# Branch convolution: each batch's pixels loaded and released in two halves of the row

**Trace summary.** One profiled execution on the slowest core, in us unless ns is written; L12 is line 12 of the kernel. 1 busy time (PEld: TensorE's weight loads), 2 busy tenths in 40 slices (PEclk: granted clock), 3 DMA queues, 4 the chain that ended last, 5 costly groups with the idle time before them and its releaser, 6 DMA issues. The chain is left out here.

```text
span 7060.4 us, 79453 instructions
## 1 busy us (share of the span) xinstructions
PE 5485.1 (78%) x25018; PEld 2278.4 (32%) x25018; DVE 5504.1 (78%) x4277; ACT 3112.5 (44%) x3615; POOL 317.6 (4%) x492
## 2 busy tenths in 40 slices
PE   0999999799998677466665677769957887995887
PEld 0333333343333377333333222222212222221222
DVE  6333333799999799889897566659989995998998
ACT  0222222111121298345552000028867775886776
POOL 0111110000000000111211000000000000000000
PEclk9999999899999878678787777779978888997888
DMA  7566555899999999498886999956657774665775
GB/s 307 176 195 195 180 186 187 234 276 271 273 273 272 246 268 234 96 231 221 235 227 180 247 268 264 261 170 244 248 224 253 266 254 146 249 247 216 263 267 210
DMA packets 1168790, 1634.67 MB, mean 232 GB/s; under 512 B 80645, under 2 KB 901574, under 8 KB 1138886
## 3 DMA queue, kind: packets, MB, share of 16 engines
q1 hardware_dynamic: 830405, 1352.75, 62.8%
q10 hardware_dynamic: 314880, 201.39, 10.1%
q0 software_dynamic: 23424, 79.66, 4.5%
HBM read 975.88 MB, written 657.67 MB: 231 GB/s over the span
## 5 line engine op out<-in xcount | busy, mean ns | idle before, releaser
L509 PE MATMUL dw_p<-dw_it,dw_tt 128*128 128x512 f32 x2304 | 1027.9, 607 | 119.5 <-DVE dw_tt L425 81.7
L548 DVE SCALAR_TENSOR_TENSOR dw_vo<-dw_vi,keep_wv,dw_vo 128x2048 f32<-128x2048 f32 x384 | 903.1, 2352 | 13.6
L874 PE MATMUL bc_p<-bc_z,bc_wc 128*32 128x256 f32 x9216 | 570.6, 413 | 346.3 <-DVE bc_z L916 346.3
L321 PE MATMUL pw_p<-pw_xh,pw_wlo 128*112 128x512 f32 x1536 | 693.8, 601 | 182.9 <-POOL pw_xh L275 182.9
L916 DVE STREAM_TRANSPOSE bc_z<-bc_xp 96x1536 f32<-96x1536 f32 (+1 forms) x256 | 718.9, 2907 | 93.6 <-DMA bc_xp<-d 93.5
L1125 PE MATMUL ap_p<-ap_vt,ap_pw 96*96 96x512 f32 x1024 | 595.8, 748 | 181.2 <-DMA ap_xt<-in_x 177.8
L509 PEld LDWEIGHTS dw_p<-dw_it,dw_tt 128*128 128x128 f32 x2304 | 442.8, 194 | 704.7 <-issue 675.0
L526 ACT ACTIVATE dw_ot<-dw_p 128x512 f32<-128x512 f32 x384 | 215.8, 599 | 931.4 <-PE dw_p L509 662.6
L376 DVE COPY pw_ut<-pw_p 112x512 f32<-112x512 f32 x384 | 247.2, 686 | 379.6 <-PE pw_p L327 377.5
L874 PEld LDWEIGHTS bc_p<-bc_z,bc_wc 128*32 128x32 f32 x9216 | 320.6, 119 | 596.4 <-issue 431.6
L321 PEld LDWEIGHTS pw_p<-pw_xh,pw_wlo 128*112 128x112 f32 x1536 | 262.0, 177 | 607.1 <-issue 533.0
(11 more groups left out here) (317 smaller groups left out, 8827.8 us busy)
## 6 DMA issues: line engine op xcount, KB each, us to landing
u<-pw_ut SPq DMA_DIRECT2D x64, 2240.0 KB, 12.7
dw_it<-u SPq DMA_DIRECT2D x192, 512.0 KB, 10.7
d<-dw_ot ACTq DMA_DIRECT2D x192, 512.0 KB, 12.1
gr_qk<-d SPq DMA_DIRECT2D x128, 768.0 KB, 9.1
bb_d<-wb_bb SPq DMA_DIRECT2D x64, 1536.0 KB, 5.2
wf_bb<-bb_d SPq DMA_DIRECT2D x64, 1536.0 KB, 7.7
bc_xp<-d SPq DMA_DIRECT2D x216, 288.0 KB, 10.0
bc_xp<-d POOLq DMA_DIRECT2D x192, 288.0 KB, 9.1
```

The source lines that it names most:

```text
L321: mm(pt[m % NBANK][e][:, :], wlo[:, wm], xh[:, h, 2 * e, cols], start=True, stop=False, skip_group_check=True)
L509: mm = nc.tensor.matmul(po[c][:, :].rearrange("p (b w) -> p b w", b=B), tt[:, h, 3 * c + dx, 0:H], it[:, h, B * c:B * (c + 1), dx:dx + W], ...
L548: nc.vector.scalar_tensor_tensor(vo[:, h], src, w, vo[:, h], ALU.mult, ALU.add).then_inc(tapped, 1)
L874: mm = nc.tensor.matmul(po[q % NBANK][32 * c4:32 * c4 + 32, :, :], wc[:, c, dx, :, :].rearrange("p j r -> p (j r)"), z[:, h, c, :, dx:dx + ...
```

**Old kernel.**

| what | value |
|---|---|
| median of 3 runs | 7065.79 us (7042.19 to 7067.03) |
| profiled execution | 7062.04 us, span 7060.4 us |
| DVE busy over the span | 5504.1 us, 78% |
| PE busy over the span | 5485.1 us, 78% |
| loop of the branch stage | 2945.5 to 3854 us of the span |

**Computes.**

```
f_all = qkv.reshape(b, hw, 3 * heads, cpg).transpose(0, 2, 1, 3)
f9 = jnp.einsum('bgnc,og->bonc', f_all, fc_w[:, :, 0, 0, 0]) + fc_b[None, :, None, None]
f_conv = f9.transpose(0, 3, 1, 2).reshape(b, 9 * cpg, h, w)
out_conv = _conv3d(f_conv[:, :, None], dep_w, groups=cpg, pad=1)[:, :, 0] + dep_b[None, :, None, None]
...
attn = jnp.where(ranks < dynamic_k, attn, -jnp.inf)
```

**Patch.** Each load of a batch becomes two, one for the pixel pieces 0 and 1 of the row and one for the pieces 2 and 3. Every DMA of a load moves half the bytes, and there are twice as many. DVE waits for a half, turns its two pieces and counts up `turned`; the queues wait for the turning of the same half of the buffer, two batches before. The semaphores for loads become 4 each in place of 2, and the waits on `turned` count halves. The number, size and order of the transposes is the same, and PE still waits for a whole pair.

```diff
@@ -746,21 +746,22 @@
-        def load(queue, i, b, pieces, sem):
+        def load(queue, i, b, half, pieces, sem):
+            ks = slice(half * NW // 2, (half + 1) * NW // 2)
             for quad, slot, r, g0, n in pieces:
                 row = d[b, bass.ds((ROUT * i + r) * ROW, ROW)].rearrange("(k w n) -> w k n", k=NW, w=S)
-                queue.dma_start(xp[S * quad:S * quad + S, b % 2, :, slot:slot + n, :].rearrange("p k s c -> p k (s c)"),
-                                row[:, :, g0 * CPG:(g0 + n) * CPG]).then_inc(sem[b % 2], 16)
+                queue.dma_start(xp[S * quad:S * quad + S, b % 2, ks, slot:slot + n, :].rearrange("p k s c -> p k (s c)"),
+                                row[:, ks, g0 * CPG:(g0 + n) * CPG]).then_inc(sem[2 * (b % 2) + half], 16)
 
         def loads(queue, pieces, sem, edge, each=None):
             def block(i, at_edge):
-                for b in range(B):
+                for b, half in itertools.product(range(B), range(2)):
                     if not (isinstance(i, int) and i == 0 and b < 2):
-                        queue.wait_ge(turned, B * i + b - 1)
+                        queue.wait_ge(turned, 2 * (B * i + b) + half - 3)
                         own_wait(queue, passed)
-                    load(queue, i, b, pieces, sem)
+                    load(queue, i, b, half, pieces, sem)
                     if edge and at_edge:
-                        load(queue, i, b, EDGE_PIECES, e_loaded)
+                        load(queue, i, b, half, EDGE_PIECES, e_loaded)
@@ -865,7 +866,7 @@
-                    pe.wait_ge(turned, B * i + 2 * h + 2)
+                    pe.wait_ge(turned, 2 * B * i + 4 * h + 4)
@@ -905,14 +906,14 @@
-                for b in (2 * h, 2 * h + 1):
-                    dve.wait_ge(p_loaded[b % 2], 16 * NL * (2 * i + b // 2 + 1))
-                    dve.wait_ge(u_loaded[b % 2], 16 * NL * (2 * i + b // 2 + 1))
+                for b, half in itertools.product((2 * h, 2 * h + 1), range(2)):
+                    dve.wait_ge(p_loaded[2 * (b % 2) + half], 16 * NL * (2 * i + b // 2 + 1))
+                    dve.wait_ge(u_loaded[2 * (b % 2) + half], 16 * NL * (2 * i + b // 2 + 1))
                     if edge:
-                        dve.wait_ge(e_loaded[b % 2], 32 * (2 * min(i, 2) + b // 2 + 1))
+                        dve.wait_ge(e_loaded[2 * (b % 2) + half], 32 * (2 * min(i, 2) + b // 2 + 1))
                     else:
                         dve.wait_ge(copied, 4 * i + 2 * h - 6)
-                    for k in range(NW):
+                    for k in range(half * NW // 2, (half + 1) * NW // 2):
                         last = nc.vector.transpose(z[rows, h, :, b % 2, 1 + S * k:1 + S * k + S],
                                                    xp[rows, b % 2, k, :, :].rearrange("p s c -> p c s"))
                     last.then_inc(turned, 1)
```

More of the change, by code:

```diff
@@ L737, in branch_conv @@
             st.sem, ("wl", "consts", "spread", "rprod", "rmade", "flagged", "al", "cmp", "rank_stored"))
-        p_loaded = [st.sem(f"p_loaded{h}") for h in range(2)]
-        e_loaded = [st.sem(f"e_loaded{h}") for h in range(2)]
-        u_loaded = [st.sem(f"u_loaded{h}") for h in range(2)]
+        p_loaded = [st.sem(f"p_loaded{h}") for h in range(4)]
+        e_loaded = [st.sem(f"e_loaded{h}") for h in range(4)]
+        u_loaded = [st.sem(f"u_loaded{h}") for h in range(4)]
         stored = [st.sem(f"stored{h}") for h in range(2)]
@@ L946, in _ @@
             turn(0, 1, True)
-            dve.wait_ge(turned, B)
+            dve.wait_ge(turned, 2 * B)
             flags(TOP, 1.0).then_inc(flagged, 1)
@@ L956, in _ @@
             body(0, True)
-            dve.wait_ge(turned, 2 * B)
+            dve.wait_ge(turned, 4 * B)
             flags(LOW, 0.0).then_inc(flagged, 1)
```

**After the run.** The edit saved 1.3% of the run time.

The changed kernel took 6968.35 us (median of 4 runs, 6954.64 to 6972.91) against 7066.41 us before, a ratio of 0.9866 (95% interval 0.984 to 0.9892). In two later groups of runs it came to 0.9894 (0.9873 to 0.9916) and 0.9872 (0.9856 to 0.9888). The profiled execution took 6972.23 us.

What follows compares the result with a forecast made beforehand. DVE was taken as the bound of the branch stage, its load wait of 93.5 us the most to win; -93.5 + 7 + 5 + 2 + 0 = -79.5 us from 7062.04 gave 6982 us, range 6955 to 7024.

Steps and rivals of the forecast that it cites:

- (1): Steady blocks of the branch stage: halves released earlier land before DVE needs them, so 13 gaps, 59.5 us, should go.
- (2): Load waits in blocks 0, 1 and 15: 17.5 of 22.5 us go, 2 us stay at block 15; 7 us left in all.
- (3): DVE's transposes beside PE's products: 1.5 more per block run beside them, each 0.30 us longer; 5 us taken.
- (4): DVE's 64 more places to wait and count, at 0.03 us each: 2 us, bounds 0 and 6.
- (5): 40 more DMAs in a block: 0.5 us of the engines, hidden under DVE's work; at the bound 12 us in all.
- A: Rival: halved loads cost more engine time and the DMA becomes the bound, a block at 53 us, 7034 us; chance 0.12.
- B: Rival: added DMAs push the engines' sum past the old block, 57.2 us a block, slower at 7097 us; chance 0.04.
- (6): PE's burst and ACT's copies after it: done 4.7 us before DVE returns to that part of `z`, so neither replaces the gap.
- C: Rival: halves of a batch land together, so the release does not help and the gap only moves; 7062 us, chance 0.06.

Runs made afterwards that it cites:

- e6: The kernel before the change, without the rank instructions on DVE (ranks all zero); 0.9989 of the kernel before.
- e1: The changed kernel with both halves of a buffer released only when the whole batch is turned, DVE still waiting by halves; 0.9897 of the kernel before.
- e2: The changed kernel with DVE waiting for both halves before turning the first, halves still released one by one; 6991.93 us, 0.9907 of the kernel before.
- e8: The changed kernel with PE making one of three products for each output; 0.985 of the kernel before, on three runs.
- e3: The changed kernel with whole-batch release and whole-batch waits restored, so that only the loads are halved; 1.0005 of the kernel before.
- e5: The changed kernel with loads, waits and releases cut into four parts in place of two; 0.9998 of the kernel before.
- e7: The changed kernel without the rank instructions on DVE (ranks all zero); 0.9812 of the kernel before.
- e10: The changed kernel with product and sum of the rank instructions moved from DVE to POOL; 6938.27 us, 0.9834 of the kernel before.

**Why the prediction was right, point by point.**

**What bounds.** The load's wait on DVE as the only gap with nothing to hide it, and its 93.5 us as the most there is to win, held: 83.8 us less between the first and the last transpose, 85.5 less waiting. That the engines idled for want of a buffer held too: e6 shows the chain of release, load and turning setting the pace, and the share went up with no more engine time per block that the rows show.

**(1) Earlier release.** All 13 steady gaps went, 59.5 us as summed. The reason was half told. The step counted the release of a half as the cause and left out that DVE's finer wait gives the same room from the other end: the first half lands before it is needed, and the second may land 5.6 us later than a whole batch may. e1 and e2 show that either alone leaves only 25.2 and 19.6 us of 106.1.

**(2) The edges.** 7 us were to stay, 8.0 did, but not where I put them: all are in block 1, none in block 15, where I had left 2. The turning of blocks 0 and 1 is done 3017.89 + 16.58 - 2936.86 = 97.6 us after its start, 111.5 before: 13.9 us won, against 17.5 worked out; block 15 won all 11.5.

**(3) and (4) PE beside the transposes, more waits.** The effect is there (e8), but its term was mis-sized: 5 + 2 us were taken, and the transposes' busy time rose by 2.1. The mean rose from 2907 to 2985 ns as foretold, yet from the first to the last of the 16 a block's transposes pass in 45.2 us, where the two pairs took 45.1: the longer records overlap, and their mean is no price.

**(5) More DMAs.** Hidden, as said; where nothing hides them (e3) they cost 12.6 us of waiting, above the 7 that I expected there and far below its bound of 60. But the limit that a further cut meets is not the engines' time, on which rivals A and B rested. It is the queue that issues, which the step had put at "24 us of a block" and dropped; doubled once more with its pauses it is 57.6 (e5).

**(6) What is late next.** The slack of 4.7 us to ACT's copies was right: with 5.6 us taken from DVE they end its idle time, 16.9 us in 22 places, 0.8 each (e7).

**Rivals.** A and B did not come: the share in the steady stretch is 0.91, not 1. C did not either: the wait is gone. The sum, -79.5 us, is 4.3 us short of the 83.8 of the stage: 5 too much in (3) and (4) and 2 too much at block 15 make it too small, 3.6 too little for blocks 0 and 1 too large, which leaves 0.9 open. That the sum comes so near is in part luck: the errors have both signs, and the largest, in (3) and (4), has the size of the miss. The rest of what the first group of runs shows (-98 us between medians) fits the spread ahead of the stage, which one kernel shows by itself; that it is this and nothing else is argued, not shown.

**What to carry to other kernels.**

With two buffers, ask how long a buffer may take from its release to its next use, and compare it with the load's whole time from issue to landing; if the DMA engines stand idle just before each release, cutting buffer, release and wait in parts wins the gap without a byte more of memory. Either the earlier release or the finer wait may bring most of it: here each alone won 64 to 66 us of the stage, both 80.7. Stop cutting when the time to issue a block's loads nears the length of the block: on POOL DMAs of at most 288, 144 or 72 KB took 0.55, 0.53 and 0.50 us each to issue in the mean, so here the price was by the piece and hardly by the byte.

**What was not expected of the hardware.**

- POOL's issue of a load took 552 ns in the kernel before (DMAs of up to 288 KB), 534 in the changed one (144) and 498 in e5 (72). In e5 it also paused up to three times a block, for 2.3 to 7.0 us; one group of pauses comes with every 80th issue, where the queue's loop starts again. What a pause is was not found.
- Products of PE on `z` slow DVE's transposes into the other part of `z`: a block is 1.8 to 2.0 us shorter when each burst is some 10 us shorter (e8).
- Product and sum of 128 x 864 floats took POOL 2.06 us each and DVE 1.06, and the 16 transposes of a block took some 0.2 us longer with POOL's beside them (e10), which may also have another cause.
